# First rows of both attentions stored and loaded from two queues, key buffers filled by GpSimd, six fillers instead of twelve

### Which function is being tuned?

```python
# first attention
Q = split_heads(x @ W_q.T); K = split_heads(x @ W_k.T); V = split_heads(x @ W_v.T)
Q = _rope(Q, pos); K = _rope(K, pos)
score = jnp.einsum('bnqd,bnkd->bnqk', Q, K) / jnp.sqrt(jnp.float32(D_K))
score = jnp.where(causal[None, None], -jnp.inf, score)
attn = jax.nn.softmax(score, axis=-1)
out = jnp.einsum('bnqk,bnkd->bnqd', attn, V)
```

### What was edited?

SyncE stores the rows of queries and keys of the first chunk and the queries of the second; ScalarE stores keys of the second chunk (in the first attention parts 1 and 2, in the gated one all three parts). The first group's ten loads are divided: SyncE issues the five of the lower rows, ScalarE the five of the upper. The fill of the first attention's key buffers with ones moves from VectorE to GpSimd, behind its part of the first layer norm. The second run of fillers before the gated attention has six matmuls instead of twelve.

```diff
--- before.py
+++ after.py
@@ -601,20 +601,20 @@
         QK_ROWS = ((qx, Q_KEPT), (kx, K_KEPT))
         KEPT = len(Q_KEPT)
 
-        def sp_stack_chunk(sp, L, c, part):
+        def stack_rows(eng, L, c, part, m):
 
             b, at = c // QH, (c % QH) * CH
-            for m, (dst, parts) in enumerate(QK_ROWS):
-                sp.wait_ge(A[L, f"part{part}"], 2 * c + m + 1)
-                for t in range(KEPT):
-                    if parts[t] == part:
-                        sp.dma_start(dst[b * H:(b + 1) * H, t * HD:(t + 1) * HD, at:at + CH],
-                                     PARTS[:, m, part, c * CH:(c + 1) * CH]).then_inc(A[L, "q_wr"], 16)
+            dst, parts = QK_ROWS[m]
+            eng.wait_ge(A[L, f"part{part}"], 2 * c + m + 1)
+            for t in range(KEPT):
+                if parts[t] == part:
+                    eng.dma_start(dst[b * H:(b + 1) * H, t * HD:(t + 1) * HD, at:at + CH],
+                                  PARTS[:, m, part, c * CH:(c + 1) * CH]).then_inc(A[L, "q_wr"], 16)
 
         def sp_stack_first(sp, L, order):
 
-            for c, part in order:
-                sp_stack_chunk(sp, L, c, part)
+            for c, part, m in order:
+                stack_rows(sp, L, c, part, m)
             sp.wait_ge(A[L, "q_wr"], 16 * 2 * KEPT * QH)
 
         def sp_stack_second(sp, L):
@@ -627,17 +627,29 @@
                       .then_inc(A[L, "q_wr"], 16)
             sp.wait_ge(A[L, "q_wr"], 16 * 2 * KEPT * (QH + 1))
 
+        def load_head(eng, L, q, k, g, par, x):
+            at = 64 * x
+            qrows, krows = group_rows(qx, g, x), group_rows(kx, g, x)
+            eng.dma_start(q[at:at + 3 * HD, :, :], qrows[0:3 * HD]).then_inc(A[L, f"ld{par}"], 16)
+            eng.dma_start(k[at:at + 3 * HD, :, :], krows[0:3 * HD]).then_inc(A[L, f"ld{par}"], 16)
+            for p in range(2):
+                eng.dma_start(q[at + 3 * HD:at + ROWS, p, :],
+                              qrows[3 * HD:4 * HD, p].unsqueeze(0).broadcast_to([3, HD, S]))\
+                   .then_inc(A[L, f"ld{par}"], 16)
+            eng.dma_start(k[at + 3 * HD:at + ROWS, :, :], krows[HD:4 * HD]).then_inc(A[L, f"ld{par}"], 16)
+
         def sp_load_group(sp, L, q, k, g, par):
             for x in range(2):
-                at = 64 * x
-                qrows, krows = group_rows(qx, g, x), group_rows(kx, g, x)
-                sp.dma_start(q[at:at + 3 * HD, :, :], qrows[0:3 * HD]).then_inc(A[L, f"ld{par}"], 16)
-                sp.dma_start(k[at:at + 3 * HD, :, :], krows[0:3 * HD]).then_inc(A[L, f"ld{par}"], 16)
-                for p in range(2):
-                    sp.dma_start(q[at + 3 * HD:at + ROWS, p, :],
-                                 qrows[3 * HD:4 * HD, p].unsqueeze(0).broadcast_to([3, HD, S]))\
-                      .then_inc(A[L, f"ld{par}"], 16)
-                sp.dma_start(k[at + 3 * HD:at + ROWS, :, :], krows[HD:4 * HD]).then_inc(A[L, f"ld{par}"], 16)
+                load_head(sp, L, q, k, g, par, x)
+
+        def act_load_first(act, L, q, k):
+
+            act.wait_ge(A[L, "q_wr"], 16 * 2 * KEPT * QH)
+            if L == 0:
+                act.wait_ge(A[0, "ones"], 1)
+            else:
+                act.wait_ge(A[1, "fill"], 3)
+            load_head(act, L, q, k, 0, 0, 1)
         LD = 160
 
         def pe_turn_out(pe, L, c, at):
@@ -983,9 +995,10 @@
             sp_load_group(sp, 0, Q0[g % 3], K0[g % 3], g, g % 3)
 
         def sp_attend0(sp):
-            sp_stack_first(sp, 0, [(c, part) for c in range(QH) for part in range(3)])
+            sp_stack_first(sp, 0, [(0, part, m) for part in range(3) for m in range(2)]
+                           + [(1, 0, 0), (1, 0, 1), (1, 1, 0), (1, 2, 0)])
             sp.wait_ge(A[0, "ones"], 1)
-            sp_load0(sp, 0)
+            load_head(sp, 0, Q0[0], K0[0], 0, 0, 0)
             sp.wait_ge(A[0, "ld0"], LD)
             for g in range(1, 3):
                 sp_load0(sp, g)
@@ -1235,9 +1248,10 @@
                     pool_x(own, edges[3], g - 5)
 
         def sp_gated(sp):
-            sp_stack_first(sp, 1, ((0, 0), (0, 1), (1, 0), (0, 2), (1, 1), (1, 2)))
+            sp_stack_first(sp, 1, [(0, 0, 0), (0, 0, 1), (0, 1, 0), (0, 1, 1), (1, 0, 0), (0, 2, 0), (0, 2, 1),
+                                   (1, 1, 0), (1, 2, 0)])
             sp.wait_ge(A[1, "fill"], 3)
-            sp_load_group(sp, 1, QS[0], KS[0], 0, 0)
+            load_head(sp, 1, QS[0], KS[0], 0, 0, 0)
             sp.wait_ge(A[1, "ld0"], LD)
             sp_load_group(sp, 1, QS[1], KS[1], 1, 1)
             sp_stack_second(sp, 1)
@@ -1555,7 +1569,7 @@
             pe_values1(pe, 1)
             pe_keep_clock_before(pe, 20)
             pe_turn_x(pe, e2, 3)
-            pe_keep_clock_before(pe, 12)
+            pe_keep_clock_before(pe, 6)
 
         def pe_between(pe):
 
@@ -1756,11 +1770,14 @@
             act_part0(act, 1, 1, (1,))
             act_part1(act, 1, 1, (0,))
             act_part1(act, 1, 1, (1,))
+            for part in range(3):
+                stack_rows(act, 1, 1, part, 1)
             act_apply(act, e2, 2)
             act.wait_ge(x_sum, e2.n_y(1))
             act_values(act, 1, 0)
             act_turned(act, e2, 2)
             act_values(act, 1, 1)
+            act_load_first(act, 1, QS[0], KS[0])
             act_apply(act, e2, 3)
             act_turned(act, e2, 3)
 
@@ -3033,6 +3050,7 @@
             ins.then_inc(p_own, 1)
             pool.wait_ge(p_own, 5)
             pool_edge(pw, edges[0])
+            pool.memset(K0_ALL, 1.0).then_inc(A[0, "ones"], 1)
             pool.wait_ge(A[0, "qf"], 2 * NC)
             for c in range(QH, NC):
                 rest_of_part0(pool, 0, c)
@@ -3075,9 +3093,18 @@
 
             act_edge(act, edges[0])
             act.wait_ge(c_in, 48)
-            for c in range(NC):
-                act_part0(act, 0, c)
-                act_part1(act, 0, c)
+            act_part0(act, 0, 0)
+            act_part1(act, 0, 0)
+            act_part0(act, 0, 1)
+            act_part1(act, 0, 1)
+            for part in range(1, 3):
+                stack_rows(act, 0, 1, part, 1)
+            act_part0(act, 0, 2, (0,))
+            act_load_first(act, 0, Q0[0], K0[0])
+            act_part0(act, 0, 2, (1,))
+            act_part1(act, 0, 2)
+            act_part0(act, 0, 3)
+            act_part1(act, 0, 3)
             for c in range(NC):
                 act_values(act, 0, c)
             act_attend0(act)
@@ -3095,7 +3122,6 @@
             own = Own(dve, v_own)
 
             dve_edge(dve, own, edges[0])
-            dve.memset(K0_ALL, 1.0).then_inc(A[0, "ones"], 1)
             dve.wait_ge(rope_in, 32)
             for c in range(QH):
                 dve_rope(dve, 0, 2 * c, 2 * c + 2)
```

### What did one profiled run look like?

The page is one execution under the profiler, slowest core; times in us unless marked ns, Lnnn a source line. Parts: engine busy times, 40 slices in busy tenths (PEclk is TensorE's granted clock), DMA queues, the critical chain, the costliest instruction groups (busy, mean ns, idle before and its releaser), DMA issues.

```text
span 1455.2 us, 22868 instructions
## 1 busy us (share of the span) xinstructions
PE 1258.5 (86%) x8314; PEld 652.2 (45%) x8330; DVE 1055.2 (73%) x1989; ACT 1123.3 (77%) x1603; POOL 348.1 (24%) x434
## 2 busy tenths in 40 slices
PE   6599999897888888888888898989999988888996
PEld 3244444463111111122211156666777765666774
DVE  8888888464766556677566678597666686777898
ACT  4178777777999999999999946654666567778985
POOL 2600001640000000001000057454545548240000
PEclk9599999999899999999999999999999999999998
DMA  5300110003100000100000030033333242011111
GB/s 195 118 25 24 30 42 3 2 3 100 58 23 17 7 22 0 39 17 6 23 1 0 1 153 1 1 82 94 101 94 104 77 135 96 30 37 31 44 44 59
DMA packets 41089, 70.51 MB, mean 48 GB/s; under 512 B 6417, under 2 KB 14865, under 8 KB 40209
## 3 DMA queue, kind: packets, MB, share of 16 engines
q1 hardware_dynamic: 40976, 69.05, 15.2%
HBM read 59.26 MB, written 9.76 MB: 47 GB/s over the span
## 4 chain that ended last, share of the span: by engine, by line
PE 32%; ACT 28%; DVE 17%; issue 16%; POOL 6%; DMA 1%; SPq 1%; POOLq 0%; ACTq 0%; DVEq 0%
ACT SHARED L1168 20%; PE PS L837 5%; PE PS L801 3%; PE PS L2179 2%; DVE PS L2389 2%; PE PS L2181 2%; PE PS L2180 2%; DVE X L284 2%; PE PS L659 2%; PE PS L726 2%; PE PS L1052 2%; PE PS L2188 1%; POOL SHARED L2212 1%; PE PS L1039 1%; DVE NM L746 1%
## 5 line engine op out<-in xcount | busy, mean ns | idle before, releaser
L1168 ACT ACTIVATE SHARED<-PS 128x1536 f32<-128x1536 f32 (+1 forms) x352 | 462.7, 1452 | 4.7 <-PE PS L1039 4.2
L1179 DVE TENSOR_TENSOR SHARED<-SHARED 128x1536 f32<-128x1536 f32 (+1 forms) x176 | 286.6, 1703 | 54.2 <-ACT SHARED L1168 54.2
L1039 PE MATMUL PS<-QS,KS 51*128 51x512 bf16 (+1 forms) x1024 | 206.7, 387 | 80.1 <-ACT SHARED L1168 77.6
L817 ACT ACTIVATE SHARED<-PS 128x512 f32<-128x512 f32 (+3 forms) x384 | 163.6, 493 | 72.5 <-PE PS L805 64.0
L1039 PEld LDWEIGHTS PS<-QS,KS 51*128 51x128 bf16 (+1 forms) x1024 | 38.7, 94 | 291.7 <-ACT SHARED L1168 281.8
L2179 PE MATMUL PS<-ROUNDED 128*128 128x512 f32 x328 | 139.2, 424 | 14.1 <-DVE ROUNDED L2376 7.5
L1052 PE MATMUL PS<-SHARED,Vg 128*16 128x512 f32 x1024 | 135.4, 602 | 0.0
L746 DVE TENSOR_REDUCE NM<-PS 128x2 f32<-128x1024 f32 (+3 forms) x128 | 124.0, 1019 | 13.0 <-PE PS L732 12.4
L2181 PE MATMUL PS<-ROUNDED 128*128 128x512 f32 x328 | 130.9, 399 | 0.0
L2180 PE MATMUL PS<-ROUNDED 128*128 128x512 f32 x328 | 130.7, 399 | 0.0
L2309 ACT ACTIVATE ROUNDED<-PS 128x512 fp32r<-128x512 f32 x100 | 59.8, 598 | 91.0 <-DVE PS L2389 91.0
(11 more groups left out here) (274 smaller groups left out, 2376.9 us busy)
## 6 DMA issues: line engine op xcount, KB each, us to landing
SHARED<-wx SPq DMA_DIRECT2D x64, 256.0 KB, 3.1
SHARED<-in_moe SPq DMA_DIRECT2D x3, 1600.0 KB, 11.2
SHARED<-wx SPq DMA_DIRECT2D x16, 224.0 KB, 3.0
SHARED<-kx SPq DMA_DIRECT2D x32, 96.0 KB
KS<-kx SPq DMA_DIRECT2D x32, 96.0 KB
SHARED<-wx SPq DMA_DIRECT2D x16, 192.0 KB, 2.8
SHARED<-wx SPq DMA_DIRECT2D x16, 160.0 KB, 2.8
qx<-SHARED SPq DMA_DIRECT2D x16, 128.0 KB, 2.4
```

What stands on the lines that cost most here:

```text
L817: act.activation(PB[t % 3][:, h, q0:CH], bank(RING0[n % 3], q0), ACT.Exp, scale=SCORE_SCALE)\
L1039: ins = pe.matmul(bank((v % 2) * GRP + f - a), KS[g % 2][r, h // 2, kt * P:kt * P + P], QS[g % 2][r, h // 2, qh * CH:(qh + 1) * CH], start ...
L1168: act.activation(dst, PS[:, (v % 2) * GRP * CH:((v % 2) * GRP + b - a) * CH], ACT.Exp if second == qh else ACT.Sigmoid, scale=SCORE_SCALE)\
L1179: dve.tensor_tensor(ex_tile(j), ex_tile(j), GR[w % RING][:, 0:(b - a) * CH], ALU.mult)\
```

### What were the times without the change?

| what | before |
|---|---|
| time, median of 3 runs | 1456.16 us (1455.62 to 1457.54) |
| profiled execution, its own time | 1457.06 us |
| its span | 1455.2 us |
| busy: PE, PEld, DVE | 1258.5, 652.2, 1055.2 us |
| busy: ACT, POOL | 1123.3, 348.1 us |
| mean granted TensorE clock | 0.967 |

### Did it help?

Run time stayed within half a per cent, down by 0.32%.

| what | before | after |
|---|---|---|
| time, median of 20 runs each | 1457.91 us | 1453.97 us (1450.5 to 1456.96) |
| ratio, with its 95% interval | | 0.9968 [0.9957, 0.9979] |
| profiled execution, its own time | 1457.06 us | 1450.5 us |
| its span | 1455.2 us | 1448.7 us |
| busy: PE, DVE | 1258.5, 1055.2 us | 1254.4, 1049.9 us |

The ratio is a gain of 4.7 us, with an interval of 3.1 to 6.3 us (1457.91 us times one minus the ratio and its bounds); the two medians lie 3.9 us apart. Single runs of either kernel spread over several microseconds, and the profiled execution after is the fastest of its 20, so its span must not be set against the one before.

A forecast was written before the change was run, and what follows sets the result against it. TensorE's waits for rows at the starts of the first and gated attentions were taken as the limit. With the memset's 0.2 inside the 4.0, 4.0 + 1.3 = 5.3 us gained gave 1450.9 us, range 1448.6 to 1454.4 us.

The forecast's parts named there:

- The first term: Start of the first attention: stores and loads on two queues and the moved memset, 4.0 us gained.
- the second: Start of the gated attention: six fillers end about 2.2 us earlier, last normalisation 0.9 us later, net gain 1.3 us.
- The memset: First attention's start: moving it to GpSimd gives about 0.2 us, as the second rope table lands at 15.1 us.
- The stores and the loads of the first attention: Last store starts 1.3 us earlier, load issues take 2.8 us less, landing time unchanged; loads there at 37.6 us.
- a far worse case: ScalarE issues over 1 us each, queues hinder each other, last normalisation 5 us later: 1460 us; chance of slower 0.05.
- all later work of this attention follows from the VectorE chain: First attention, behind its start: the 4.0 us gained there carries to all its later work.
- The sign: Gated attention's start: a net gain, forecast at 1.3 us.
- the two terms' roles: Gated attention's start: fewer fillers gain about 2.2 us, ScalarE's own issues delay the last normalisation by 0.9 us.

The follow-up runs named there:

- first attention's part alone: The changed kernel with the gated attention's stores and loads on one queue and twelve fillers, as before; 0.9979 [0.9963, 0.9994] of the time before.
- gated part alone: The changed kernel with the first attention as before, all on one queue and memset on VectorE; 0.9977 [0.9963, 0.9991] of the time before.

### Why was the prediction nearly right, and where it was not?

**The outcome and its cause.** The change gains 4.7 us of 1457.9 (ratio 0.9968 [0.9957, 0.9979]), where 5.3 us were forecast. It comes from two places. Each is a wait of TensorE for rows of queries and keys that go to device memory and back before an attention can begin. At the first, the score matmuls start 1.4 to 2.1 us earlier, 1.2 to 1.5 us of it by the split of the ten loads over two queues. At the second, the divided queues bring the rows before they are needed and six fillers fewer make use of it, 1.7 to 1.9 us. With the first attention's part alone the kernel took 0.9979 [0.9963, 0.9994] of the time before, with the gated part alone 0.9977 [0.9963, 0.9991]. In the traces the first part brings the last exponential of that attention 2.0 to 2.5 us earlier (287.9 us before, 285.9 with this part alone, 285.4 with the whole change), and the gated part shortens the way from the last bias term to the first gated exponential from 7.71 us to 6.04 us, and to 5.80 us when made alone.

That 5.3 and 4.7 us lie so close is in part luck. The forecast was 4.0 us for the first attention and 1.3 us for the gated one; the traces before and after show 1.7 us at the first score, 2.8 us just ahead of the gated attention (of which 0.6 us go with an early rise of TensorE's clock in that one execution) and 1.7 us at the gated one. The first term was too large and the second too small. The time itself was 3.1 us above the 1450.9 us forecast. More than half of that comes from the start of the reckoning: its 1456.16 us, a median of three runs, lay 1.8 us below the median of twenty.

**The memset.** It was said that VectorE's memset hides the landing of the second rope table, so that moving it gives 0.2 us. The first rotary product started at 15.36, 15.36 and 15.37 us in the three kernels with the memset on VectorE, and at 14.96 to 15.36 us, 15.19 us in the mean, in the five with it on GpSimd, where it waits for that table. So 5 us of memset were worth 0.2 us, as said; the 0.4 us between the traces before and after is in part the table's landing, which varies.

**The stores and the loads of the first attention: the term that was mis-sized.** The forecast took the issue time that two queues save, 1.3 us for the stores and 2.8 us for the loads, and let every transfer land as fast after its issue as before; that gave 4.0 us, with the loads landed at 37.6 us, close to VectorE's last rotary sum. The issues were saved about as forecast: the last store was issued 1.6 us earlier, and the load issues took 2.6 us from the first to the last instead of 5.2. But the landing came later by most of it. The last store took 3.60 us instead of 2.35, the last load 4.63 us instead of 3.35, and the first score matmul moved by 1.7 us, from 41.88 to 40.17 us; two more traces of either start of the kernel give 1.4 to 2.1 us. With the loads alone put back on one queue the last one landed after 3.57 us again and the first score came at 41.70 us, so splitting the loads is worth 1.2 to 1.5 us. With the stores alone put back on one queue the last took 2.38 us, and the first score came at 40.66 us, so sharing them is worth 0.2 to 0.5 us. That the queues hinder each other had been named as a risk, but only as part of a far worse case.

These windows show how busy the core's 16 DMA engines were while the last stores ran (29.5 to 31.5 us) and around the loads, before and then after; the last three columns are granted TensorE clock, DMA busy share, GB/s:

```profile
29.50:31.50 2.00, 0.57 (x2) 0.00 (x0) 1.86 (x4) 0.38 (x1) 0.00 (x0) 1.00 0.74 203
34.00:36.00 2.00, 2.00 (x20) 2.00 (x20) 1.86 (x4) 0.00 (x0) 0.00 (x0) 1.00 0.29 104
38.00:40.00 2.00, 0.00 (x0) 0.00 (x0) 0.00 (x0) 0.81 (x2) 2.00 (x3) 1.00 0.32 92
```

```profile
29.50:31.50 2.00, 0.24 (x1) 0.00 (x0) 1.86 (x4) 0.63 (x1) 0.00 (x0) 1.00 0.96 295
34.00:36.00 2.00, 2.00 (x20) 2.00 (x20) 1.86 (x4) 0.00 (x0) 0.00 (x0) 1.00 0.56 194
38.00:40.00 2.00, 0.00 (x0) 0.00 (x0) 0.00 (x0) 1.13 (x2) 2.00 (x3) 1.00 0.12 47
```

For the stores this shows what is full. Issued from two queues they keep the 16 engines 0.96 busy where one queue kept them 0.74 busy, and the same holds in every kernel of this case: 0.92 to 0.99 in the four with shared stores, 0.74 in each of the four without. With the engines that busy, an earlier issue can gain little. For the loads it is otherwise. Their share is 0.77 from 34.5 to 35.5 us, but only 0.12 in the last two microseconds before the landing (0.12 to 0.17 in the four kernels with split loads). In half-microsecond windows it stands at 0.20 and 0.19 from 38 to 39 us, as much as three of the 16 engines do (an estimate: 0.19 times 16 is 3.0), and packets of both queues are among this rest. So it is shown that loads issued from two queues at once land later after their issue, with most of the engines idle at the end. Not shown is why the rest runs on so few; the loads that write the same rows three times (`broadcast_to([3, HD, S])` in the diff) would fit, and the traces don't say which engine took a packet. The Trainium skill, "DMA: Bandwidth & Descriptors", section "Issuing engines are not separate DMA queues", says that transfers started by different engines run on the same 16 DMA engines and interleave, and that starting them on several "will only save the time on the sequencer it takes to initiate the DMA". The runs agree with it: about 2.7 us of issue time went when the loads were split (last issue at 35.2 to 35.4 us against 38.0), and 1.1 to 1.6 us of it came back as a longer landing.

**What the earlier start was worth afterwards.** It was said that all later work of this attention follows from the VectorE chain. It did, and a little came on top: 1.7 us at the first score, 1.9 us at the first exponential, 2.5 us at the last. The last 0.6 us go with TensorE's clock, which is at half (0.50, 1.2 GHz) from 42.3 to 79.8 us before and from 41.5 to 75.6 us after; in its last few microseconds there TensorE is busy all the time. That rise is not the change's doing, as it moves from run to run; with the first attention's part alone the last exponential came 2.0 us earlier.

**The gated attention.** The forecast was 1.3 us net: six fillers fewer and rows there in time, less 0.9 us for a normalisation that waits for ScalarE's own issues. It measured 1.7 us. The sign held, and so did the two terms' roles, but both were larger than forecast: the run of fillers became 3.0 us shorter (4.44 to 1.46 us) instead of 2.2, and the normalisation started 1.3 us later behind its bias term (1.55 us instead of 0.23) instead of 0.9.

The fillers gained more because they met TensorE at full clock. Before, TensorE had idled 2.62 us before it turned the last activations, and the fillers behind that ran at half clock (0.50, 1.2 GHz). Now it idled 0.34 us, because ScalarE's issues push the first run of twenty fillers later, and the clock was whole (1.00, 2.4 GHz). With the gated attention's queues and fillers put back as before it idled 2.63 us and twelve took 4.44 us again; with the queues divided and twelve fillers kept they took 2.75 us.

The normalisation lost more for a reason that the forecast did not have. ScalarE's nine issues took 2.73 and 2.81 us, 5.5 us as forecast. But the four stores stand ahead of the normalisation of the third chunk, so TensorE, which waits for that, idled 3.52 us instead of 1.26, and its clock fell to half from 331.6 to 335.1 us. ScalarE's stretch from that normalisation to the end of the last operation ahead of its loads, in which it waits for TensorE's results, took 5.4 us instead of 4.1. In all six kernels with divided queues TensorE idled 3.5 us there. In five its clock fell, the stretch took 4.6 to 5.6 us, and the normalisation started 0.9 to 2.2 us after its bias term. In the sixth the clock stayed whole (1.00), the stretch took 4.1 us and the normalisation started after 0.24 us, as before. So in that execution the issues fitted into ScalarE's 4.6 us of idling, and the 0.9 us came near the measured 1.3 us by luck.

What each half of the gated part does is seen from the start of that normalisation to the first gated exponential: 7.5 and 7.8 us with one queue and twelve fillers, 5.5 and 5.6 us with divided queues and twelve, 4.5 to 4.9 us with divided queues and six. So the queues are worth 2 us there and the fewer fillers behind them 1 us, less what the late normalisation takes. With twelve fillers kept and the clock fallen, the queues gained nothing from the bias term on (7.79 us against 7.71). The cut of the fillers without the queues was not run; the trace before, where the score matmuls still wait for a load 0.23 us after the twelfth filler, speaks for no gain.

### What carries over to other kernels?

When issues are divided over a second queue, count the saved issue time as an upper bound and take the landing afresh: here about half of it came back as longer landings, and 1.2 to 1.5 us were kept of 2.7. A compute engine that issues transfers pays for them in its own stream: look for the next operation on the critical path behind the issues, and move them to where that engine idles anyway. Ask also who waits for that engine meanwhile: here TensorE's wait grew from 1.3 to 3.5 us, and in five of six kernels its clock fell to half behind it. Once the loads are early, whatever stood in the shadow of the wait, here the filler matmuls and then the load of ScalarE's table, becomes the last wait and has to be looked at as well.

### What did the runs show of the hardware that was not expected?

The moment at which TensorE's clock rises from half to full in the first attention is not the same from run to run, though the instructions up to there are nearly the same. It was 75.6 us after the change, 77.4 with the first part alone, 79.8 before, 77.7 to 80.1 in three more, and 89.6 and 91.0 us in the two kernels with twelve fillers and divided queues. Yet up to there the first of these two is the kernel after the change and the second is the kernel before it; they differ only in work that comes 250 us later. TensorE was busy without a gap at half clock in the first of the two from 74 to 89 us, and nearly so in the second, as its last windows there show (after the window's length PE's busy time; third from the end the clock):

```profile
86.00:88.00 2.00, 2.00 (x20) 0.55 (x18) 1.29 (x2) 1.68 (x3) 0.00 (x0) 0.50 0.00 0
88.00:90.00 2.00, 2.00 (x14) 0.31 (x10) 1.23 (x1) 1.09 (x2) 0.00 (x0) 0.50 0.00 0
90.00:92.00 2.00, 1.89 (x22) 0.84 (x19) 0.62 (x1) 0.98 (x3) 0.00 (x0) 0.74 0.00 0
```

From the first to the last exponential of this attention it took 213.9 us with the earliest rise, 214.4 to 214.8 us in the middle and 218.5 us with either of the two late ones. That is nearly as much as the whole change gains. The same two executions lost 3 us more behind it: their clock fell to half once again between the first two attentions, from 291.0 to 297.7 us in the first (its window below) and from 292.4 to 299.2 us in the second, where it stayed at 1.00 in the other six:

```profile
292.00:296.00 4.00, 3.19 (x18) 1.58 (x7) 0.55 (x2) 1.88 (x2) 0.00 (x0) 0.50 0.02 4
```

From the last exponential to the bias term it took 54.4 and 54.6 us in these two and 51.4 to 51.7 us in the others. Of the eight profiled executions these two took longest, 1460.1 and 1465.2 us. Among the executions of the kernel before, the four at 1465.5 to 1465.9 us have a mean granted clock of 0.958, and those below 1459 us one of 0.962 to 0.968. So the clock goes with the spread of several microseconds between single runs. What sets these moments stays open, and with one execution of each kernel so does whether the two kernels themselves bring it about.
